# A decoder layer's causal attention: the mask for the row maxima, added by VectorE instead of TensorE

### What is the reference?

```python
scores = jnp.einsum('bhqd,bhkd->bhqk', qf, kf) * scale
causal = jnp.triu(jnp.ones((S, S), dtype=bool), k=1)
scores = jnp.where(causal, -jnp.inf, scores)
weights = jax.nn.softmax(scores, axis=-1)
out = jnp.einsum('bhqk,bhkd->bhqd', weights, v)
```

### Which lines change?

The mask product after each score product is gone, and the score product closes the accumulation itself. The mask tile is four times as wide, with zeros in its first 384 columns and the triangle in its last 128, so that its last w columns are the mask of a tile of w keys. VectorE's maximum becomes a two-operand operation: it adds the mask to the scores, writes the sum over the scores in PSUM, and reduces it by maximum into the same small tile. The old operation negated the maximum; now the scaling after it does. The wait ahead of the maximum stands in instructions of its own (`wait_apart`: a wait, then an increment of a semaphore that nothing waits for). The masking in step `bk` stays.

```diff
-        mask_qk = sb(sa, "mask_qk", [P, P], BF16)
+        mask_qk = sb(sa, "mask_qk", [P, TT, P], BF16)
...
-            pool.memset(mask_qk[:, :], 0.0).then_inc(consts, 1)
+            pool.memset(mask_qk[:, :, :], 0.0).then_inc(consts, 1)
...
-            pool.affine_select(out=mask_qk[:, :], in_=mask_qk[:, :], compare_op=ALU.is_ge, fill=NEG, base=0,
+            pool.affine_select(out=mask_qk[:, TT - 1], in_=mask_qk[:, TT - 1], compare_op=ALU.is_ge, fill=NEG, base=0,
...
-                            nc.tensor.matmul(score[:, o:o + w], qcT[0:K3, i, t * P:(t + 1) * P], kcT[0:K3, i, 0:w],
-                                             start=True, stop=False)
-                            mm = nc.tensor.matmul(score[:, o + w - P:o + w], identb[:, :], mask_qk[:, :],
-                                                  start=False, stop=True)
+                            mm = nc.tensor.matmul(score[:, o:o + w], qcT[0:K3, i, t * P:(t + 1) * P], kcT[0:K3, i, 0:w],
+                                                  start=True, stop=True)
...
+            causal = mask_qk[:, :, :].rearrange("p t n -> p (t n)")
...
-                                dve.wait_ge(max_ready, g * len(MAX_LAST) + (list(MAX_READ).index(t) + 1))
+                                wait_apart(max_ready, g * len(MAX_LAST) + (list(MAX_READ).index(t) + 1))
                             o, w = OFF[t + 1], (t + 1) * P
-                            nc.vector.tensor_reduce(nmf[:, t, i % G:i % G + 1], max_bank(b, i)[:, o:o + w], AX, ALU.max, negate=True)\
-                                .then_inc(max_done, 1)
+                            nc.vector.tensor_tensor_reduce(max_bank(b, i)[:, o:o + w], max_bank(b, i)[:, o:o + w], causal[:, S - w:S], 1.0, NEG,
+                                                           ALU.add, ALU.max, nmf[:, t, i % G:i % G + 1]).then_inc(max_done, 1)
...
-                            ts_(nm16[:, :, K3:K3 + G], nmf[:, :, :], 1.0 / SNM, None, ALU.mult).then_inc(nm_ready, 1)
+                            ts_(nm16[:, :, K3:K3 + G], nmf[:, :, :], -1.0 / SNM, None, ALU.mult).then_inc(nm_ready, 1)
```

### What did one profiled run look like?

How to read it: one execution, slowest core, us unless ns; L and a number is a source line. 1 busy time by engine, 2 the same in 40 slices (tenths; PEclk the granted TensorE clock), 3 DMA queues, 4 the chain that set the end, 5 groups by cost and what they waited for, 6 DMA issues and landing times.

```text
span 1639.8 us, 27856 instructions
## 1 busy us (share of the span) xinstructions
PE 1465.8 (89%) x10404; PEld 898.9 (55%) x10404; DVE 1194.8 (73%) x2027; ACT 900.5 (55%) x1448; POOL 778.2 (47%) x693
## 2 busy tenths in 40 slices
PE   6699888897688889587999999999999999999984
PEld 2357666575544444243655665566556665666554
DVE  3777796978359999967776667666766676667657
ACT  3357676765544544554465556555655565556542
POOL 3745261821313314778464456445644564456422
PEclk9899898988589999878999999999999999999997
DMA  9500010003010210120001000100010001000002
GB/s 297 200 27 2 28 53 29 27 28 104 27 52 27 77 52 1 58 72 13 26 27 39 27 27 27 39 27 26 27 39 27 26 27 39 27 27 27 13 1 103
DMA packets 68148, 74.68 MB, mean 46 GB/s; under 512 B 9008, under 2 KB 46512, under 8 KB 66992
## 3 DMA queue, kind: packets, MB, share of 16 engines
q1 hardware_dynamic: 67440, 68.68, 12.9%
q10 hardware_dynamic: 576, 4.19, 0.7%
HBM read 49.66 MB, written 10.49 MB: 37 GB/s over the span
## 4 chain that ended last, share of the span: by engine, by line
PE 67%; DVE 14%; issue 9%; POOL 5%; ACT 4%; SPq 1%; DMA 0%; DVEq 0%; ACTq 0%; POOLq 0%
PE banks L1168 48%; PE banks L913 7%; PE banks L1006 2%; PE banks L1022 2%; PE banks L967 2%; PE banks L984 2%; DVE nmf L1547 2%; ACT pf L1260 1%; DVE wk L1667 1%; DVE top L1671 1%; PE banks L1008 1%; DVE cat L1529 1%; DVE attf L1678 1%; POOL mid L890 1%; POOL xsum L817 1%
## 5 line engine op out<-in xcount | busy, mean ns | idle before, releaser
L1168 PE MATMUL banks<-xc,w 128*128 128x512 f16 x2688 | 588.9, 381 | 15.6 <-ACT banks L1211 15.6
L1168 PEld LDWEIGHTS banks<-xc,w 128*128 128x128 f16 x2688 | 263.8, 98 | 335.3 <-ACT banks L1211 21.3
L1168 PE MATMUL banks<-wd,mid 128*128 128x256 f16 x2688 | 296.5, 273 | 4.7 <-ACT banks L1211 2.8
L1168 PEld LDWEIGHTS banks<-wd,mid 128*128 128x128 f16 x2688 | 262.8, 98 | 39.3 <-ACT banks L1211 3.1
L890 POOL TENSOR_TENSOR mid<-m,mid 128x512 f16<-128x512 f32 x64 | 74.6, 1165 | 315.5 <-ACT mid L1211 315.4
L1211 ACT ACTIVATE banks<-banks 128x512 f32<-128x512 f32 x192 | 108.3, 578 | 186.6 <-PE banks L1168 186.6
L890 POOL TENSOR_TENSOR mid<-msum,mid 128x512 f16<-128x512 f32 x128 | 186.1, 1472 | 0.0
L1492 DVE SCALAR_TENSOR_TENSOR w<-stage,w 128x512 f16<-128x512 f32 (+1 forms) x56 | 62.9, 1163 | 103.7 <-ACT w L1211 103.7
L1211 ACT ACTIVATE mid<-msum 128x512 f16<-128x512 f32 x128 | 81.1, 634 | 86.2 <-DVE msum L1854 30.1
L782 POOL TENSOR_TENSOR plo<-pf,phi 128x1280 f16<-128x1280 f32 x24 | 63.6, 2654 | 118.5 <-ACT phi L1211 118.4
L1547 DVE TENSOR_REDUCE nmf<-banks 128x1 f32<-128x512 f32 (+3 forms) x256 | 107.1, 480 | 10.2 <-PE banks L986 9.7
(11 more groups left out here) (252 smaller groups left out, 2975.0 us busy)
## 6 DMA issues: line engine op xcount, KB each, us to landing
stage<-w_fold SPq DMA_DIRECT2D x24, 256.0 KB, 3.0
stage<-in_Wg SPq DMA_DIRECT2D x24, 256.0 KB, 3.2
stage<-in_Wu SPq DMA_DIRECT2D x24, 256.0 KB, 3.1
stage<-in_Wd SPq DMA_DIRECT2D x24, 256.0 KB, 2.8
vcat<-vnext SPq DMA_DIRECT2D x8, 528.0 KB, 3.5
x_in<-in_x SPq DMA_DIRECT2D x4, 1024.0 KB, 6.4
x_res<-in_x SPq DMA_DIRECT2D x4, 1024.0 KB, 6.3
c_raw<-in_ctx SPq DMA_DIRECT2D x4, 1024.0 KB, 5.5
```

The costliest lines, as they stand in the source:

```text
L1168: mm = nc.tensor.matmul(out, l(x, i), r(y, i), start=start and i == 0 and j == 0, stop=stop and i == k - 1 and j == 2, skip_group_check=True)
```

### How fast was the old version?

| what | value |
| --- | --- |
| time, median of 3 runs | 1641.64 us (1635.55 to 1646.35) |
| span of the profiled execution | 1639.8 us |
| TensorE busy | 1465.8 us (89%) |
| VectorE busy | 1194.8 us (73%) |
| ScalarE busy | 900.5 us (55%) |
| GpSimd busy | 778.2 us (47%) |
| score products for the maxima (line 984) | 256, from 82.4 to 407.6 us |
| maxima (line 1547) | 256, 107.1 us busy |

### What did the forecast say?

No engine was taken as full in the attention stage; TensorE and VectorE wait for each other in fixed orders. TensorE's -10 us, VectorE's +12 and a few us for waits gave +4 net: 1646 us, range 1624 to 1676.

### What happened to the run time?

New time over old: 1.0052, so slower.

The changed kernel takes 1647.76 us (median of 20 runs, 1641.84 to 1660.62) against 1642.65 us for the kernel before in the same runs: a ratio of 1.0052, 95% interval 1.0033 to 1.0071, or 8.5 us slower (0.0052 x 1642.65). Differences in us are the ratio applied to the median of the kernel before. The profiled execution spans 1655.1 us and is one of the longer ones. Of its 15.3 us over the span before, 5.2 lie ahead of the first maximum (88.39 against 83.21 us), whose start lies anywhere from 77.6 to 88.4 us in the profiles of the seven kernels of this document, 9.9 between the first maximum and the end of the last (335.9 against 326.0 us), and next to nothing behind it.

A forecast was written before the change was run, and what follows sets the result against it.

The forecast's parts named there:

- TensorE's relief: Attention stage: dropping 256 mask products saves TensorE 0.05 to 0.11 us each, 14 to 28 us; about -10 us shows.
- VectorE's longer maxima: Attention stage: more than half of VectorE's 18 us addition shows on the path, +12 us, since maxima also release score banks.
- waits in instructions of their own: Ahead of the maxima in the attention stage: the separate wait instructions add a few us.
- VectorE's addition: Attention-stage maxima: delivering the row's maximum adds 0 to 37 us to VectorE; half taken, 18 us.
- streaming the second operand: VectorE's new maximum: two-operand operation takes 688 ns for 512 columns, plain maximum 684, so streaming should cost nothing more.
- 16 us of slack: VectorE in one attention batch, busy 65.14 of 81 us: an addition of about 4.6 us a batch stands against this.

### Why was the prediction right, and which of its terms were not?

The forecast was 1646 us, within 1%: 4 us slower, as the sum of -10 for TensorE's relief, +12 for VectorE's longer maxima and +2 for waits in instructions of their own. Measured were 8.5 us slower (interval 5.4 to 11.7). The direction is right and the size near, in part by luck: the maxima were taken as longer than they are and less of their length was taken to show than does, and these two errors partly cancel.

**The main cause.** VectorE's longer maxima set the outcome. With the new maxima and all the mask products still on TensorE the kernel took 0.99% more (interval 0.66 to 1.33), or 16.2 us; with a plain maximum of 128 columns added per head instead, which makes VectorE's maxima longer by about the same (12.7 us in all against 10.5), it took 1.00% more (0.72 to 1.29), or 16.4 us. The length is what costs, not the form of the operation.

**VectorE's addition: inside its bounds as a length, wrong in what of it shows.** The prediction bounded it by 0 to 37 us and took 18. The maxima cost VectorE 10.5 us more, 164 ns a head from start to start; streaming the second operand is nearly free, as forecast (695 ns against 684 for 512 columns), and the accumulator's read of 139 ns hides largely under the next operation. The Trainium skill says on its page "VectorE: DVE Perf Modes", in "Two Vector instructions with no wait between them", that an operation which also writes out its accumulator is two instructions; the trace agrees, with 256 reads beside 256 operations. The step that failed is the next one: that the addition, 4.6 us a batch, stands against 16 us of slack, so that only 12 of 18 us show. VectorE's idle time, 16 us of an 81 us batch, was no slack: all of the addition shows, 16.2 us of time (interval 10.8 to 21.8) for 10.5 us of work. One way in which it shows is in the rows. The maxima release the score banks, and with the old products and the new maxima the score products waited 13.3 us for a maximum to be read:

```profile
L984 PE MATMUL banks<-kcT,qcT 96*128 96x512 f16 (+3 forms) x256 | 67.4, 333 | 14.7 <-DVE nmf L1549 13.3
```

The profiles with longer maxima have 8.8 to 13.3 us of this wait, those with the old length 3.6 to 6.8.

**Where the rest may come from.** With the added plain maxima 16.4 us (interval 11.8 to 21.2) came out of 12.7 us of work, so that more comes out than goes in is likely and not beyond the intervals. Two things in the profiles would account for it. First, VectorE's busy time in the stage, from the first head's exponential to the last head's, grew by 16.0 us in the changed kernel, not 10.5. Part of the rest is single instructions held up behind GpSimd. Here is one, on VectorE and then on GpSimd in the changed kernel:

```profile
141.10 3.15 DVE L1529 TENSOR_TENSOR cat<-rows,cat 128x512 f16<-128x512 f32 x1
```

```profile
141.09 2.61 POOL L782 TENSOR_TENSOR plo<-pf,phi 128x1280 f16<-128x1280 f32 x1
```

The median of that VectorE instruction is 0.69 us. It starts 0.01 us behind GpSimd's and ends 0.55 us after GpSimd's does. In the kernel before the order was the other way round, and VectorE's instruction took 0.68 us:

```profile
133.70 0.68 DVE L1529 TENSOR_TENSOR cat<-rows,cat 128x512 f16<-128x512 f32 x1
```

```profile
133.84 3.02 POOL L782 TENSOR_TENSOR plo<-pf,phi 128x1280 f16<-128x1280 f32 x1
```

The same happens in the run with the longer plain maximum:

```profile
139.36 3.11 DVE L1530 TENSOR_TENSOR cat<-rows,cat 128x512 f16<-128x512 f32 x1
```

```profile
139.30 2.62 POOL L783 TENSOR_TENSOR plo<-pf,phi 128x1280 f16<-128x1280 f32 x1
```

The three profiles with longer maxima have three or four VectorE instructions of about 3 us in the stage that run beside this GpSimd operation, the four with the old length none or one; all but one in each of the three are normalizations of a tile (line 1590 of the changed kernel). In the changed kernel they hold VectorE for about 7.2 us beyond their medians, in the kernel before for 2.3. The Trainium skill describes the case of the pairs above on its page "SBUF — State Buffer", in "Who interferes with whom": a VectorE instruction with two SBUF inputs contends with a GpSimd instruction that reads SBUF, and the one that issues first makes the other wait; the pairs above agree. No run took these collisions away, so their share in the 16.2 us is read from single profiles and not isolated.

Second, TensorE's clock fell. With the new maxima and the old products the same 3486 matmuls kept TensorE busy for 302.7 us of the stage, and with the longer plain maxima for 301.6, against 295.1 us before (293.4 with the split waits alone). At the lower of its two clock levels (1.2 and 2.4 GHz) it spent 97.8 and 94.8 us of the stage, against 84.7 and 78.6. Counted with half of the busy time at the lower level, which is an estimate from the trace's matmul and clock records, the work at the full clock is 259 to 261 us in all four. So the lower clock accounts for the longer busy time; TensorE's idle time grew by 7 to 8 us as well. No run isolates what the clock makes of the 16.2 us.

**TensorE's relief: near in the sum, nothing by itself.** The prediction took 14 to 28 us off TensorE and let 10 of it show. With the mask products left out and the plain maxima kept, the time moved by 0.03% (interval -0.23 to +0.30%): nothing that can be told from zero, where 10 us of gain had been counted. In the changed kernel, where VectorE is slower, the relief seems to be worth 16.2 - 8.5 = 7.7 us, from two comparisons whose intervals leave anything from 1.5 to 14 us. With the mask products made twice it cost 10.0 us. So with the plain maxima a product removed gives back less than a product added costs. In the run without products TensorE's busy time in the stage fell by only 7.1 us, while the time that it spent at the lower clock level rose from 84.7 to 95.0 us; with the products doubled that time was 81.7 us and the busy time grew by 11.3 us. By the same estimate the work at the full clock fell by 12.5 us and grew by 11.4, about the same both ways and somewhat under the 14 to 28 us of the prediction. The lower clock thus took back about 5 us of the relief. That the products are gone is not why the changed kernel is slower, by way of the clock or otherwise: with all of them back and the new maxima kept, the time at the lower level was 97.8 us, against the changed kernel's 93.8, and the kernel was slower still.

**The waits.** The couple of microseconds for the waits that stand as instructions of their own were not seen: with those alone the time moved by -0.03% (interval -0.27 to +0.21%), which leaves room for at most 3.4 us.

### What carries over to other kernels?

Where two engines hand work to each other in a fixed order and both are busy for three quarters of the time or more, do not count their idle time as slack: here 12.7 us of added VectorE work cost 16.4 us and 256 added products cost 10.0, while products taken away, with the plain maxima kept, returned nothing measurable. Before work is moved from one such engine to the other, measure what it takes on each from start to start in the rows. Test both halves of a move apart, one engine's addition and the other's relief, since their sum hides how large each is.

### What was not expected of the hardware?

A VectorE instruction can wait ten times its length for GpSimd. In the start of the kernel before, one instruction that normally takes 0.7 us ended only behind a GpSimd instruction of 7.5 us that touches just four partitions; VectorE's row joins two instructions, and the second is the held one:

```profile
71.82 8.22 DVE L1529 TENSOR_TENSOR cat<-rows,cat 128x512 f16<-128x512 f32 x2
```

```profile
72.00 7.50 POOL L789 TENSOR_SCALAR_AFFINE_SELECT kcT<-kcT 4x8192 f16<-4x8192 f16 x1
```

In the profiled run with split waits alone, where VectorE's pair started ahead of that GpSimd instruction, it took its normal time:

```profile
73.33 1.28 DVE L1529 TENSOR_TENSOR cat<-rows,cat 128x512 f16<-128x512 f32 x2
```

Its first maximum started at 78.04 us instead of 83.21. The long wait is in the profiles of both the kernel before and the changed one, so it is no part of the difference. Of the seven profiles four have it, and their first maxima start at 83.2 to 88.4 us; in the three without it they start at 77.6 to 81.9 us. That it makes some of the spread between runs of one kernel is likely and was not tested.
